# Tile products moved ahead of a check, a residual add split over two engines, and an expert choice made in two halves of tokens

### Which function is being tuned?

```python
# SC: fifth layer, on x normalised over its 32 channels (_ln_c)
def _L2_conv_ref(x, W):
    rows = jnp.moveaxis(x, 1, 0)
    def step(carry, row):
        new = row + jax.nn.relu(conv1d_same(carry, W))    # 9 taps, 32 to 32 channels
        return (new, new)
    _, outs = jax.lax.scan(step, rows[0], rows[1:])
    return jnp.moveaxis(jnp.concatenate([rows[0][None], outs], axis=0), 0, 1)
# R1 and R2: a scan over 128 steps of y = sigmoid(norm(x @ W.T) + y @ V.T)
# F3: last layer, 8 experts, 2 chosen for each of 16384 tokens
def _L3_ffn_ref(x, router_w, router_b, expert_w, expert_b):
    router_probs = jax.nn.softmax(x @ router_w + router_b, axis=-1)
    top_p, top_i = jax.lax.top_k(router_probs, 2)
    top_p = top_p / jnp.sum(top_p, axis=-1, keepdims=True)
    expert_out = jnp.einsum('bnd,edc->bnec', x, expert_w) + expert_b
    gathered = jnp.take_along_axis(expert_out, top_i[..., None], axis=2)
    return jnp.einsum('bnk,bnkc->bnc', top_p, gathered)
```

### What does the change do?

The tile products of the second half go into their own four PSUM banks, and twelve of its sixteen stand ahead of the wait for R1's flag. The array they read (`XM`) is laid out so that its operands are contiguous in runs of 32; what turns the rows back reads the other layout, in a second array. The add after the scan is split: DVE adds the first half of the rows, while ACT copies the second half out of PSUM and POOL adds it. F3's choice is made for tokens 0 to 63 of each partition once four of the eight router blocks are there, then for tokens 64 to 127 as far as the difference of the two best logits; the rest of the second half's choice stands between the first strips.

Left out below are the semaphores' new names and counts and the general forms behind the flags.

```diff
@@ -274,7 +274,7 @@
         f0.ready = [[x_added(t0, q)] for q in range(Q)]
         t1.ready = [[(f0.s["done"], min(2 * (q % 4) + 2 + SEGI * (q // 4), SEGI // 2))] for q in range(Q)]
         r1.ready = [[x_added(t1, q)] for q in range(Q)]
-        r2.ready = [[(v2.s["act"], v2.at["act"] + q + 1)] for q in range(Q)]
+        r2.ready = [[(v2.s["act"], v2.at["act"] + G + q + 1)] for q in range(Q)]
         t3.ready = x_chunks(r2)
         f3.ready = [[x_added(t3, q)] for q in range(Q)]
         for L in (t0, t1, t3, f3):
...
@@ -402,6 +402,7 @@
             warm_table(act, ACT.Sqrt)
             act.wait_ge(const_pool, POOL_CONSTS)
             if L is r2:
+                rows_out_act(act)
                 for b in range(Q // 2):
                     rows_back_act(act, b)
             for u in range(LN_STEPS):
...
@@ -820,8 +821,9 @@
         XT = SQR[:, :].rearrange("p (s n) -> p s n", s=S)
-        XS = XR[:, :].rearrange("p (s n) -> p s n", s=S)
-        XM = XR[:, :].rearrange("p (s n m) -> p s m n", s=S, m=G)
+        XM = XR[:, :].rearrange("p (s m n) -> p s m n", s=S, m=G)
+        XS = XT
+        XS_M = SQR[:, :].rearrange("p (s n m) -> p s m n", s=S, m=G)
         XT_BANKS = [0, 1, 2, 3, 4, 5, 6, 4]
         BACK_BANKS = [4, 5, 6, 7, 2, 3, 4, 5]
...
@@ -836,18 +838,34 @@
             eng.wait_ge(v1.s["ps"], v1.at["ps"] + b + 1)
             dst, src = XT[:, 4 * b:4 * b + 4, :], bank(XT_BANKS[b]).rearrange("p (s n) -> p s n", s=4)
             if b >= 4:
-                eng.tensor_copy(dst, src).then_inc(v1.s["dve"], 1)
+                eng.tensor_copy(dst, src).then_inc(v1.s["side"], 1)
             else:
                 eng.activation(dst, src, ACT.Copy).then_inc(v1.s["act"], 1)
         def rows_back_pe(pe, b):
-            pe.wait_ge(sc.s["done"], sc.at["done"] + G * (b // 4 + 1))
+            if b // 4:
+                pe.wait_ge(v2.s["side"], v2.at["side"] + G)
+            else:
+                pe.wait_ge(sc.s["done"], sc.at["done"] + G)
             if b >= 6:
-                pe.wait_ge(v2.s["act"], v2.at["act"] + b - 5)
+                pe.wait_ge(v2.s["act"], v2.at["act"] + G + b - 5)
             for s in range(4 * b, 4 * b + 4):
                 m = pe.transpose(bank(BACK_BANKS[b])[:, s % 4 * N:(s % 4 + 1) * N], XS[:, s, :], ident[:, :])
             m.then_inc(v2.s["ps"], 1)
+
+        def rows_out_act(act):
+
+            for m in range(G):
+                act.wait_ge(sc.s["y_ps"], sc.at["y_ps"] + G + m + 1)
+                act.activation(XCENT[0][:, m, :], bank(m), ACT.Copy).then_inc(v2.s["act"], 1)
+
+        def rows_add_pool(pool):
+
+            for m in range(G):
+                pool.wait_ge(v2.s["act"], v2.at["act"] + m + 1)
+                pool.tensor_tensor(XS_M[:, S // 2:, m, :], XM[:, S // 2:, m, :],
+                                   XCENT[0][:, m, :].rearrange("p (s n) -> p s n", n=NB), ALU.add).then_inc(v2.s["side"], 1)
         def rows_back_act(act, b):
...
@@ -1221,7 +1239,10 @@
                 turn_y(1).then_inc(L.s["y_ps"], 1)
             pe.wait_ge(L.s["chk"], L.at["chk"] + 4)
             pe.transpose(bank(check_bank(L))[0:1, GC:2 * GC], mv[:, 10:11], ident[:, :]).then_inc(L.s["chk_ps"], 1)
-            if L is not r1:
+            if L is r1:
+                for g in range(G - 1):
+                    scan_turn(pe, 1, g).then_inc(sc.s["zt_ps"], 1)
+            else:
                 turn_y(2).then_inc(L.s["y_ps"], 1)
                 turn_y(3).then_inc(L.s["y_ps"], 1)
             pe.wait_ge(L.s["flag"], L.at["flag"] + 2)
...
@@ -1348,13 +1371,13 @@
             dve.tensor_copy(old[:, :, :], inner).then_inc(L.s["edge"], 1)
             if L is r1:
                 dve.wait_ge(v1.s["act"], v1.at["act"] + 4)
-                dve.wait_ge(v1.s["dve"], v1.at["dve"] + 4)
+                dve.wait_ge(v1.s["side"], v1.at["side"] + 4)
                 for k in range(CHUNK):
                     for h in STREAM_ORDER[1]:
                         dve.wait_ge(L.s[f"step_y{h}"], L.at[f"step_y{h}"] + WARM + k + 2)
                         first = h * NS_N * CHUNK + k
                         dve.tensor_tensor(
-                            XS.rearrange("p s n -> p n s")[:, bass.ds(first, NS_N, CHUNK), :],
+                            XM.rearrange("p s m n -> p n m s")[:, bass.ds(first // G, NS_N, CHUNK // G), first % G, :],
                             XT.rearrange("p s n -> p n s")[:, bass.ds(first, NS_N, CHUNK), :], chunks(Y, k + 1, h), ALU.add)\
                             .then_inc(L.s["x1"], 1)
...
@@ -1423,7 +1447,7 @@
             rows = slice(g * C, (g + 1) * C)
             for m in range(G):
-                i = pe.matmul(bank(g)[m * C:(m + 1) * C, :], cent[rows, rows],
+                i = pe.matmul(bank(G * half + g)[m * C:(m + 1) * C, :], cent[rows, rows],
                               XM[rows, half * (S // 2):(half + 1) * (S // 2), m, :], start=True, stop=True)
             return i
...
@@ -1442,9 +1466,11 @@
                 pe.wait_ge(L.s["zt"], L.at["zt"] + G * (half + 1))
                 if half:
                     pe.wait_ge(L.s["z"], L.at["z"] + 1)
+                else:
+                    pe.wait_ge(L.s["centred"], L.at["centred"] + 1)
                 for k in range(G):
                     for g in range(G):
-                        m = pe.matmul(bank(4)[g * C:(g + 1) * C, 0:N], to_var[:, k * C:(k + 1) * C],
+                        m = pe.matmul(bank(0)[g * C:(g + 1) * C, 0:N], to_var[:, k * C:(k + 1) * C],
                                       scan_unit(Z, half, g)[:, k * N:(k + 1) * N], start=(k == 0), stop=(k == G - 1))
                 m.then_inc(L.s["var_ps"], 1)
...
@@ -1452,20 +1478,18 @@
                 pe.wait_ge(L.s["rstd"], L.at["rstd"] + half + 1)
                 for k in range(G):
                     for g in range(G):
-                        if half and k == 0:
-                            pe.wait_ge(L.s["z"], L.at["z"] + g + 1)
+                        if k == 0:
+                            name = "z" if half else "centred"
+                            pe.wait_ge(L.s[name], L.at[name] + g + 1)
                         rows = slice(g * C, (g + 1) * C)
-                        m = pe.matmul(bank(4 + g)[:, k * N:(k + 1) * N], from_var[rows, k, :, :], VRSTD[rows, half, :],
+                        m = pe.matmul(bank(g)[:, k * N:(k + 1) * N], from_var[rows, k, :, :], VRSTD[rows, half, :],
                                       start=True, stop=True)
                         if k == G - 1:
                             m.then_inc(L.s["rstd_ps"], 1)
             pe.wait_ge(L.s["w_pool"], L.at["w_pool"] + SCAN_COPIES + 2)
+            scan_turn(pe, 1, G - 1).then_inc(L.s["zt_ps"], 1)
             variances(0)
-            for g in range(G):
-                pe.wait_ge(L.s["zt"], L.at["zt"] + g + 1)
-                pe.wait_ge(L.s["centred"], L.at["centred"] + g + 1)
-                scan_turn(pe, 1, g).then_inc(L.s["zt_ps"], 1)
             deviations(0)
             variances(1)
             deviations(1)
...
@@ -1476,16 +1500,22 @@
             def deviation(half):
                 act.wait_ge(L.s["var_ps"], L.at["var_ps"] + half + 1)
-                act.activation(VSTD[:, half, :], bank(4, N), ACT.Sqrt, bias=eps[:, L.eps:L.eps + 1], scale=1.0 / C)\
+                act.activation(VSTD[:, half, :], bank(0, N), ACT.Sqrt, bias=eps[:, L.eps:L.eps + 1], scale=1.0 / C)\
                     .then_inc(L.s["std"], 1)
             deviation(0)
             for g in range(G):
                 act.wait_ge(L.s["zt_ps"], L.at["zt_ps"] + G + g + 1)
                 scan_square(act, 1, g).then_inc(L.s["zt"], 1)
+
+            def keep(g):
+                act.activation(XCENT[1][:, g, :], bank(G + g), ACT.Copy).then_inc(L.s["centred"], 1)
+
+            keep(0)
+            keep(1)
             deviation(1)
-            for g in range(G):
-                act.activation(XCENT[1][:, g, :], bank(g), ACT.Copy).then_inc(L.s["centred"], 1)
+            keep(2)
+            keep(3)
         def scan_norm_dve(dve):
             L = sc
...
@@ -1500,7 +1530,7 @@
             def scale(half, g):
                 dve.wait_ge(L.s["rstd_ps"], L.at["rstd_ps"] + G * half + g + 1)
                 at = (2 * g + half) * HALF
-                dve.tensor_tensor(GATE[:, at:at + HALF], XCENT[half][:, g, :], bank(4 + g), ALU.mult)\
+                dve.tensor_tensor(GATE[:, at:at + HALF], XCENT[half][:, g, :], bank(g), ALU.mult)\
                     .then_inc(L.s["z"], 1)
             for half in range(2):
...
@@ -1653,12 +1683,10 @@
                                 dve.wait_ge(L.s["g_conv"], r * (2 * CHUNK) + pair * 4 + (L.at["g_conv"] + 2 * k + h + 1))
                                 row_step(pair * 2 + k, h).then_inc(L.s[f"g_row{h}"], 1)
                 dve.wait_ge(L.s["g_turned"], L.at["g_turned"] + 1)
-            for half in range(2):
-                for m in range(G):
-                    dve.wait_ge(L.s["y_ps"], L.at["y_ps"] + G * half + m + 1)
```

(121 more changed lines are left out.)

### Where does the old version spend its time?

One profiled execution on the slowest core, in us unless ns is written; L12 is line 12 of the kernel. 1 busy time (PEld: TensorE's weight loads), 2 busy tenths in 40 slices (PEclk: granted clock), 3 DMA queues, 4 the chain that ended last, 5 costly groups with the idle time before them and its releaser, 6 DMA issues.

```text
span 537.6 us, 8964 instructions
## 1 busy us (share of the span) xinstructions
PE 422.2 (79%) x3226; PEld 318.7 (59%) x3226; DVE 369.6 (69%) x1181; ACT 231.8 (43%) x571; POOL 220.3 (41%) x289
## 2 busy tenths in 40 slices
PE   3788867976798867998599868897699668629996
PEld 2455754665355753895499744896357557416664
DVE  4988687748797489457544497006977596698885
ACT  1497645611576546676300045674488534000000
POOL 2599187001476086000000023000568196049994
PEclk9999999678798999999999979898599986559999
DMA  9300000000000000000000000000000000001223
GB/s 171 80 2 1 1 1 0 1 3 0 1 1 1 0 2 2 0 2 1 2 1 0 2 1 2 1 1 1 1 1 2 1 0 2 0 0 21 40 40 59
DMA packets 34671, 6.05 MB, mean 11 GB/s; under 512 B 33713, under 2 KB 34369, under 8 KB 34626
## 3 DMA queue, kind: packets, MB, share of 16 engines
q1 hardware_dynamic: 34626, 5.46, 5.8%
HBM read 3.36 MB, written 2.10 MB: 10 GB/s over the span
## 4 chain that ended last, share of the span: by engine, by line
PE 49%; DVE 36%; ACT 6%; POOL 4%; issue 2%; DMA 1%; SPq 1%; DVEq 0%; ACTq 0%; POOLq 0%
PE psum L1564 7%; DVE ab L749 6%; DVE moments L334 6%; PE psum L1149 5%; PE psum L1148 5%; DVE ab L733 4%; PE psum L468 4%; PE psum L1737 3%; PE psum L623 3%; PE psum L593 3%; PE psum L634 2%; POOL z L394 2%; PE psum L1757 2%; PE psum L1742 2%; ACT z_t L372 2%
## 5 line engine op out<-in xcount | busy, mean ns | idle before, releaser
L593 PE MATMUL psum<-wp_L,z_t 64*128 64x320 f32 x384 | 66.5, 480 | 3.4 <-ACT z_t L372 2.1
L334 DVE BATCH_NORM_STATS2 moments<-x_cols 128x6 f32<-128x64 f32 x448 | 61.7, 214 | 1.4 <-DMA x_cols<-in_x_dram 1.2
L468 PE MATMUL psum<-ident,z 128*128 128x128 f32 x224 | 44.6, 338 | 22.9 <-POOL z L394 20.4
L468 PEld LDWEIGHTS psum<-ident,z 128*128 128x128 f32 x224 | 31.9, 174 | 46.8 <-POOL z L394 33.7
L372 ACT ACTIVATE z_t<-psum 128x512 f32<-128x512 f32 x56 | 40.0, 719 | 31.4 <-PE psum L468 31.2
L593 PEld LDWEIGHTS psum<-wp_L,z_t 64*128 64x128 f32 x384 | 34.7, 197 | 29.8 <-issue 25.8
L389 POOL MEMSET z<- 128x16 f32 x32 | 4.0, 125 | 111.8 <-DVE z L320 111.4
L1279 ACT ACTIVATE ab<-psum,mv 128x128 f32<-128x128 f32 x108 | 39.7, 367 | 15.7 <-PE psum L1149 5.3
L394 POOL TENSOR_TENSOR z<-x_cols,stats 128x512 f32<-128x512 f32 x21 | 22.0, 1046 | 58.0 <-DVE stats L340 57.5
L1149 PE MATMUL psum<-ab,R_vt 128*128 128x128 f32 x216 | 45.5, 293 | 0.0
L1148 PE MATMUL psum<-z_t,wbnt 128*128 128x128 f32 x216 | 43.0, 282 | 0.8 <-DVE wbnt L1341 0.8
(11 more groups left out here) (269 smaller groups left out, 905.7 us busy)
## 6 DMA issues: line engine op xcount, KB each, us to landing
x_cols<-in_x_dram SPq DMA_DIRECT2D x16, 128.0 KB, 2.8
out_dram<-x_rows SPq DMA_DIRECT2D x32, 64.0 KB, 1.9
par<-in_par_dram SPq DMA_DIRECT2D x1, 644.5 KB
w<-in_w_dram SPq DMA_DIRECT2D x4, 64.0 KB, 2.3
w<-in_w_dram SPq DMA_DIRECT2D x1, 256.0 KB, 2.6
mask<-in_mask_dram SPq DMA_DIRECT2D x1, 64.0 KB, 2.8
row<-in_row_dram SPq DMA_DIRECT2D x1, 3.3 KB
w_bias<-in_w_dram SPq DMA_DIRECT2D x1, 8.0 KB, 1.9
```

The source lines that it names most:

```text
L334: m = dve.bn_stats(moments[:, q, k:k + 2, :].rearrange("p k m -> p (k m)"), X4[:, SQ * q + s, g:g + 2, :].rearrange("p g c -> p c g"))
L468: m = pe.transpose(bank(b % 2)[:, k * N:(k + 1) * N], block_of(Z)(4 * b + k), ident[:, :])
L593: m = pe.matmul(bank(slot_bank(s) + h, 2 * 5 * C), ZT[rows, s, :], wp[l][rows, :, :], start=True, stop=True)
```

### How fast was the old version?

| What | Value |
| --- | --- |
| median of 3 runs (lowest, highest) | 539.05 us (538.66, 541.92) |
| the profiled execution | 539.38 us |
| its span in the profile | 537.6 us |
| busy share of PE, DVE, ACT, POOL | 79%, 69%, 43%, 41% |
| chain that ended last: PE, DVE, ACT, POOL | 49%, 36%, 6%, 4% |
| 490 to 530 us, 40 us of F3's strips: PE, DVE, POOL busy | 39.92, 34.55, 39.06 us |
| 462 to 480 us, F3's choice: PE, DVE, POOL busy | 3.07, 17.55, 2.53 us |
| granted TensorE clock, 313 to 320, 462 to 480, 480 to 490, 490 to 530 us | 0.66, 0.50, 0.75, 1.00 |
| POOL half sum (L1848), 128x512, mean of 31 | 1267 ns |

### What was expected?

The prediction took chains of waits as the bound, with POOL pacing the strips (39.06 of 40 us). Gains of 9.5 us in F3, 2 us after the scan and 3 us ahead summed to 14.5 us: 524.5 us, range 520.0 to 529.5.

### Did it help?

Change in run time: -1.6%.

The changed kernel takes 531.74 us (median of 4 runs, 531.37 to 531.89) against 539.09 us before. The ratio, taken over all these runs, is 0.9836 with a 95% interval of 0.9806 to 0.9866 (the two medians divided give 0.986, inside it): 7.3 us faster, half of the 14.5 us forecast, and outside the range.

What follows compares the result with a forecast made beforehand.

Steps and rivals of the forecast that it cites:

- The first strip comes 12 us earlier: In F3, choosing for the first half during DVE's 8.46 us wait was to have the first strip weighed at about 467, not 479.12.
- 2.5 us of it are given back: In F3's strips, the rest of the second half's choice and POOL's two weight products were to cost 2.5 us, leaving 9.5 us.
- Ahead of the scan 3 us are won: Between variances and deviations, most of the second half's 3.29 us of products were to leave the chain, winning 3 us.
- Behind the scan 2 us are won: After the scan, with four of eight adds left on DVE, its first moments were to start about 2 us earlier.
- The rival: the clock: In F3's strips, PE at half clock for six pairs would lose 19 us, giving 544 us; slower by over 1%: 0.02.

### Why was the prediction wrong?

The main cause of the measured outcome is the choice of experts in two halves: alone it took the kernel to 531.15 us, 8.6 us below the kernel before beside it, while the two other parts together, without it, took 540.03 us against 539.8. The direction was right. The step that failed is in the sum of 14.5 us: its terms of 3 us ahead of the scan and 2 us behind it. The first took durations at full clock over to a sparser order and put a fall of PE's clock at nothing; the second left PE's turning of the blocks, which runs at half clock before and after, out of the path. Measured together, the two parts gave nothing.

- **The first strip comes 12 us earlier.** It held: from the start of F3's last normalisation instruction to the first strip it took 15.37 instead of 26.95 us, 11.6 us less. DVE had stood idle for 8.46 us waiting for all eight router blocks though four were there; now the first half's choice fills that time.
- **2.5 us of it are given back**, for the rest of the second half's choice between the strips and POOL's two weight products. It was 3.55 us. The six choice instructions cost about what was foreseen: at nearly the same granted clock (0.93 and 0.94) the strips took 56.53 us with them and 54.28 us without them, 2.25 us. POOL's products cost nothing that shows, as both were still there at 54.28 us, against 54.20 us before the change. Left out of the term was PE's clock. It was 0.50 from 4 to 10 us after the first strip, and the strips took 57.75 us: 1.2 us more than at 0.93. The prediction also had POOL alone pace the strips, busy for 39.06 of 40 us; PE was busy for 39.92 of the same 40. The price of the six, 3.7 us by their size, was low too: in the trace they took 4.72 us, beside POOL's sums.
- **Ahead of the scan 3 us are won.** Nothing was: from R1's last step to the scan it took 17.97 us, against 17.92. Two things were wrong. First, at full clock the change was worth only half of the term. With six useless products put into PE's pauses the clock stayed at 1.00, and the same stretch took 16.31 us, 1.6 us less than before. The 3.29 us of products between variances and deviations did leave, but ACT's root and DVE's reciprocal, 1.43 us, stay there; and the faster products (1.15 instead of 2.03 us) gained nothing by the variances' start, since the last four stand right ahead of it with 1.06 us. Second, without the useless products the clock took this 1.6 us back. PE was busy 5.71 instead of 7.01 us from 249 to 258 us, its granted clock fell to 0.50 at 257 us, and the second variances and deviations took 1.97 and 2.17 us, against 1.08 and 1.24 with the clock kept up. The scan behind it, too, took 43.49 instead of 41.32 us.
- **How far the change causes the fall is argued, not shown.** The old code of this stretch also lost the clock, in one of its two profiles (19.62 us for the stretch), and so did the new code in all five in which PE was not filled there. Over all executions the granted clock of the whole kernel was 0.892 with the first two parts alone (ten) and 0.897 before (thirteen). That the two parts give nothing is measured: the ratio was 1.0001 (0.9967 to 1.0035).
- **Behind the scan 2 us are won.** R2's first normalised block came 0.6 us sooner, and 0.1 us was left at the end of R2. DVE was indeed free 4 us earlier, its first moments started 2 us earlier as foreseen, and POOL's adds ended at 316.3 us, before the 317.1 us at which DVE's had ended. The prediction had ACT wait for POOL's adds. What bound was PE, which turned the blocks back at half clock (0.85 us each; the granted clock was 0.66 from 313 to 320 us before and 0.62 after), and ACT, whose first deviations stand behind the fifth block in its stream. With PE at full clock the block came 0.7 us sooner still, now bound by POOL's adds, and most of that was lost again at 338 to 342 us, where PE went into R2's steps at a clock of 0.50.
- **The rival: the clock.** I had named the clock as the way to be slower, but in the strips alone, where it cost about 1 us of the 19 us feared. It struck in the two stretches that I had counted as won.

The Trainium skill says, in "TensorE: Matmul & The Clock Gate", Part 1, that PE's default is the throttled state and that activity lifts it; it adds that the same kernel sees the change of clock at other places from run to run. By that rule, the traces agree on both: useless products kept the clock up, and the same old code took 17.92 us at full clock and 19.62 us where the clock fell.

### What carries over to other kernels?

Before work is taken off PE in a stretch where PE has pauses, read the granted clock there: the products that remain may cost twice, and a chain measured at full clock is then a lower bound. A long wait of one engine for the last of several equal pieces is worth splitting, and this is priced by when the first pieces are ready and what the engine still has to do by then. Work moved between the steps of a loop whose engines are nearly full (here PE with 39.92 and POOL with 39.06 of 40 us) comes back in part, here as 2.25 us for 4.7 us of instructions, and a fall of PE's clock in the same strips comes on top, here 1.2 us.

### What did the runs show of the hardware?

- **The same 16 tile products of 512 columns took 2.03 us with operands 16 bytes apart and 1.15 us with operands in runs of 32.** The Trainium skill, in "SBUF — State Buffer", Door 1, says that SBUF gives its full bandwidth only while accesses fall at least twice into one line of 16 bytes; the strided operand had one element in each, and the two durations agree with it.
- **DVE's adds did not gain by it.** Four of 128x512 elements took 3.90 us with x read in runs of 32 and the result written 16 bytes apart, and eight took 8.01 us with both 16 bytes apart: 0.98 and 1.00 us each.
- **POOL and DVE lengthen each other.** POOL's half sum takes 1.27 us, but 1.72 beside the second half's choice on DVE, and there a comparison of 0.69 us took 0.94 us and a multiplication of 0.42 us took 0.83 us. DVE's timeline in the changed kernel, the multiplication alone, the same beside POOL, and the comparison, and then POOL's:

```profile
454.88 0.42 DVE L1834 TENSOR_TENSOR ranks<-ranks,rank 128x512 bf16<-128x512 bf16 x1
...
472.07 0.83 DVE L1834 TENSOR_TENSOR ranks<-ranks,rank 128x512 bf16<-128x512 bf16 x1
...
475.93 0.94 DVE L1839 TENSOR_TENSOR ab<-ranks,rmax 128x512 f32<-128x512 bf16 x1
```

```profile
474.25 1.27 POOL L1909 TENSOR_TENSOR z<-gate 128x512 f32<-128x512 f32 x1 [0.22 <-DVE gate L1871]
475.59 0.72 POOL L1914 TENSOR_TENSOR z<-z 128x256 f32<-128x256 f32 x1
476.27 1.72 POOL L1909 TENSOR_TENSOR z<-gate 128x512 f32<-128x512 f32 x1
```

The Trainium skill, in "SBUF — State Buffer", Who interferes with whom, says that a DVE instruction with two SBUF inputs contends with a GpSimd instruction that reads SBUF. The comparison from 475.93 has two, and the sum that starts in its time is the long one.

The largest case is in the kernel before. The same multiplication on DVE took 0.69 us alone, and 2.34 us beside POOL's weight product:

```profile
464.52 0.69 DVE L1801 TENSOR_TENSOR ranks<-ranks,rank 128x1024 bf16<-128x1024 bf16 x1
...
471.72 2.34 DVE L1801 TENSOR_TENSOR ranks<-ranks,rank 128x1024 bf16<-128x1024 bf16 x1
```

```profile
470.98 2.53 POOL L1858 TENSOR_TENSOR ab<-ab,squares 128x1024 f32<-128x1024 f32 x1 [17.91 <-ACT squares L1774]
```
